# Image fronts in a row ahead of the step loop, statistics of images 8 to 15 spread over later steps, expert folds placed in other steps

**Profile.** One profiled execution on the slowest core, in us unless ns is written; L12 is line 12 of the kernel. 1 busy time (PEld: TensorE's weight loads), 2 busy tenths in 40 slices (PEclk: granted clock), 3 DMA queues, 4 the chain that ended last, 5 costly groups with the idle time before them and its releaser, 6 DMA issues.

```text
span 452.7 us, 9591 instructions
## 1 busy us (share of the span) xinstructions
PE 368.3 (81%) x2688; PEld 268.1 (59%) x2688; DVE 295.2 (65%) x1075; ACT 261.0 (58%) x662; POOL 221.2 (49%) x316
## 2 busy tenths in 40 slices
PE   1667778988989878999777888407999999999875
PEld 1334345666666546666544445205998888888774
DVE  4443557899999988999999655341555555555312
ACT  2333337898888869888766651303455555555403
POOL 1122123437666665666666624330567666666700
PEclk9999989999999999999999998856999999999989
DMA  7012342557656683657451000034233333321168
GB/s 251 7 49 72 89 106 57 164 148 189 170 147 151 159 235 94 185 134 194 116 159 54 26 14 25 24 118 120 66 96 93 95 90 95 95 72 47 48 249 320
DMA packets 43226, 52.33 MB, mean 116 GB/s; under 512 B 8211, under 2 KB 35763, under 8 KB 43027
## 3 DMA queue, kind: packets, MB, share of 16 engines
q1 hardware_dynamic: 38214, 41.01, 33.0%
q0 software_dynamic: 4544, 9.38, 6.2%
q10 hardware_dynamic: 416, 1.33, 1.0%
HBM read 33.74 MB, written 19.76 MB: 118 GB/s over the span
## 4 chain that ended last, share of the span: by engine, by line
DVE 29%; PE 26%; ACT 18%; issue 12%; DMA 6%; POOL 2%; SPq 2%; DVEq 2%; ACTq 1%; POOLq 0%
DVE gT_both L1097 5%; DVE mneg L908 5%; PE PV L1162 4%; ACT rest L751 4%; PE MX L1174 3%; DVE yb L1105 3%; ACT ys L760 3%; PE W L1273 2%; DMA prob<-res 2%; ACT xT L744 2%; PE MX L1140 2%; PE W L1294 2%; DMA slots<-rows,dest 2%; PE W L1295 2%; ACT prob L594 2%
## 5 line engine op out<-in xcount | busy, mean ns | idle before, releaser
L908 DVE TENSOR_REDUCE mneg<-MX 128x2 f32<-128x512 f32 x128 | 84.3, 677 | 9.1 <-PE MX L1140 8.6
L594 ACT ACTIVATE prob<-EX 128x512 f32<-128x512 f32 x128 | 70.9, 598 | 12.2 <-PE EX L1150 10.8
L519 POOL DMA_INDIRECT slots<-rows,dest x64 | 63.3, 988 | 27.2 <-issue 15.4
L1140 PE MATMUL MX<-kst,qst 96*128 96x256 bf16 x256 | 50.1, 279 | 2.6 <-DVE mneg L908 2.4
L1150 PE MATMUL EX<-qst,kst 99*128 99x256 bf16 x256 | 45.9, 274 | 6.0 <-ACT prob L594 4.9
L1409 PE MATMUL W<-w2s,gT_both 128*128 x312 | 42.6, 280 | 2.5 <-DVE yb L1105 1.5
L1409 PEld LDWEIGHTS W<-w2s,gT_both 128*128 128x128 f32 x312 | 38.6, 191 | 8.9 <-issue 7.2
L580 POOL DMA_INDIRECT res<-ys,xt_more x36 | 35.3, 981 | 16.9 <-ACT ys L760 11.4
L1399 PE MATMUL EX<-xT,Ae_both 128*128 128x256 f32 x156 | 41.5, 389 | 0.0
L539 POOL TENSOR_TENSOR parts<-rest,parts 128x512 bf16<-128x512 f32 x16 | 18.6, 1164 | 41.2 <-ACT parts L673 41.0
L1089 DVE COPY Ae_both<-A 128x512 f32 x39 | 16.7, 430 | 32.8 <-PE PV L1399 19.9
(11 more groups left out here) (204 smaller groups left out, 829.2 us busy)
## 6 DMA issues: line engine op xcount, KB each, us to landing
qk_parts<-parts SPq DMA_DIRECT2D x16, 384.0 KB, 3.0
qst<-qk_parts SPq DMA_DIRECT2D x16, 192.0 KB
kst<-qk_parts SPq DMA_DIRECT2D x16, 192.0 KB
xt_more<-slots SPq DMA_DIRECT2D x18, 130.0 KB, 2.1
qst<-qk_parts SPq DMA_DIRECT2D x16, 128.0 KB
kst<-qk_parts SPq DMA_DIRECT2D x16, 128.0 KB
X<-res SPq DMA_DIRECT2D x4, 512.0 KB, 6.6
prob<-res SPq DMA_DIRECT2D x4, 512.0 KB, 7.4
```

The source lines that it names most:

```text
L519: pool.indirect_dma_start(out=slots, out_offset=bass.IndirectOffsetOnAxis(ap=dest[q][:, n, k:k + 1], axis=0), in_=rows[q][:, n, k, :], in_ ...
L594: act.activation(prob[:, h, :, :], EX[h % 2][:], ACT.Exp, scale=SCALE).then_inc(s["ex_ok"], 1)
L908: dve.tensor_reduce(mneg[p][:, 2 * pair:2 * pair + 2, k], MX[c % 2][:], AX.X, ALU.max, negate=True).then_inc(s["mx_ok"], 1)
L1140: mm = pe.matmul(MX[c % 2][:, u, :], stack(qst, b, h, k * P, P), stack(kst, b, h), start=True, stop=True)
```

**Old kernel.**

- median of 3 runs: 456.25 us (456.17 to 458.24)
- the profiled execution: 454.51 us, its span 452.7 us
- TensorE busy: 368.3 us, 81%
- VectorE, ScalarE, GpSimd busy: 65%, 58%, 49%
- chain that ended last: VectorE 29%, TensorE 26%, ScalarE 18%, issue 12%, DMA 6%

**Reference program.**

```python
x = x + _L0_conv_ref(_gn(x), ...)      # group norm; q, k, v; gamma * (v k^T) q + xn
t = _to_tokens(x)                      # 16 images x 256 tokens x 128
t = t + _L1_attn_ref(_ln_t(t), ...)    # 8 heads of 16
t = t + _L1_ffn_ref(_ln_t(t), ...)     # softmax router, top 2 of 8 experts
# expert: h = t @ w1 + b1; silu(h @ wg + bg) * (h @ wv + bv) @ w2 + b2
x = _from_tokens(t, x)
```

**Modification.** The fronts of images 0 to 3 and the second parts of images 0 and 1 leave the loop and are written out ahead of it on each engine, fronts one behind the other, parts of images 0 and 1 between them; the query of these fronts goes to bank EX[0] and the values of images 0 and 1 to bank PV, where both shared W[2] before. The loop begins with step 3 (SyncE's still with step 0), and takes fronts only from image 4 on. The statistics of images 8 to 15 are taken in steps 3 and 4 (four images each), averaged in step 5 in W[1] and scaled in step 6. Folds and their copies go to other places of steps 19 to 21; the loads of weights are issued at other steps. The new functions hold the same instructions as the inline blocks that they replace.

```diff
+LAST_GROUP = RAMP + 1
-EXPERT_AT = (5, 6, 7, 8, 9, 10, 13, 16)
+EXPERT_AT = {2: 2, 3: 3, 4: 6, 5: 9, 6: 12, 7: 16}
+def front(b):
+    return RAMP <= b < B
-def steps(eng, step, last):
+def steps(eng, step, last, first=RAMP - 1):
...
# SyncE
+            load_expert(0)
+            load_expert(1)
-                if t == RAMP:          # b1, bg, bv
+                if t == RAMP + 1:
-                if t == RAMP + 7:      # b2s and the pad rows of the slots
+                if t == RAMP + 4:      # b2s
+                if t == RAMP + 6:      # pad rows
-                if t == RAMP + 10:     # w2s
+                if t == RAMP:
...
# GpSimd
+            group_roots(*GN[1], 1)
+            root_of_t(0)
+            lo_parts(0, 0)
+            root_of_t(1)
+            group_roots(*GN[2], 2)
+            root_of_t(2)
+            lo_parts(1, 1)
+            root_of_t(3)
...
# ScalarE: step
-                if t == B + 5:
-                    folded(4, 5, 6)
                 if live(t - 1):
+                    first_norm(t - 1, o)
...
+                if t == B + 4:
+                    folded(2, 3)
...
-                if t == B + 3:
-                    folded(2, 3)
+                if t == B + 4:
+                    folded(4, 5)
                 if t == B + 5:
-                    folded(7)
+                    folded(6, 7)
# ScalarE: ahead of the steps
             norm_x(0, 0)
             norm_plus_x(0, 0)
+            spare_q, spare_v = EX[0][0:KD, 0, :], PV[:, 0, :]
+            query(0, 0, spare_q)
+            vk_columns(0, 0)
+            rows_of_t(0)
+            norm_x(1, 1)
+            first_norm(0, 0)
+            normed_columns(0, 0)
+            query(1, 1, spare_q)
+            vk_columns(1, 1)
+            norm_plus_x(1, 1)
+            hi_parts(0, 0)
+            norm_x(2, 0)
+            rows_of_t(1)
+            mid_parts(0, 0)
+            values(0, spare_v)
...
# VectorE: step
-                if t + 1 < len(GN):
-                    group_variance(*GN[t + 1], t + 1)
+                if t == LAST_GROUP:
+                    group_variance(*GN[3], 3, W[1][:, 0:2 * (B - GN[3][0])])
-                if t + 1 < len(GN):
-                    group_scales(*GN[t + 1], t + 1)
+                if t == LAST_GROUP + 1:
+                    group_scales(*GN[3], 3)
+                if t in (LAST_GROUP - 2, LAST_GROUP - 1):
+                    lo, hi = GN[3]
+                    channel_stats(*((lo, (lo + hi) // 2), ((lo + hi) // 2, hi))[t - LAST_GROUP + 2])
+                if t == LAST_GROUP - 1:
+                    channel_moments(*GN[3], 3)
+                if t == B + 4:
+                    bias_rows(0)       # after the router's first operations; before: ahead of them
+                if t == B + 5:
+                    bias_columns(0)    # before: at the end of step B + 4
+                    bias_columns(1)
# VectorE: ahead of the steps
+            key_values(0, 0)
+            channel_stats(*GN[1])
+            channel_moments(*GN[1], 1)
+            first_sum(0, 0)
+            group_variance(*GN[1], 1)
+            first_stats(0, 0, iter(()))
+            group_scales(*GN[1], 1)
+            key_values(1, 1)
+            channel_stats(*GN[2])
+            first_sum(1, 1)
+            remainder(0, 0)
...
# TensorE: step
-                if t == B + 5:
-                    fold_whole(6, 7)
...
                 if t == B + 4:         # after weigh of image 15
-                    fold_bias(0, 1, 2, 3)
+                    fold_whole(2, 3)
...
                 if t == B + 4:         # after the router's product
-                    fold_bias(4, 5, 6, 7)
+                    fold_bias(0, 1, 2, 3)
+                if t == B + 5:
+                    bias_to_columns(1)
+                    fold_whole(6, 7)
...
-                if t == B + 3:         # after the output product wo
-                    fold_whole(2)
                 if t == B + 4:
+                    fold_bias(4, 5, 6, 7)
+                    fold_whole(4, 5)
                     bias_to_columns(0)
-                    fold_whole(4)
-                    bias_to_columns(1)
-                    fold_whole(5)
-                if t == B + 3:         # after the third exponential
-                    fold_whole(3)
# TensorE: ahead of the steps
+            key_values(0, 0)
+            query(0, 0, spare_q)
+            value_by_key(0, 0)
+            conv_output(0, 0)
+            group_means(*GN[1], 1)
+            rows_of_t(0, 0)
+            key_values(1, 1)
+            query(1, 1, spare_q)
+            pe.wait_ge(s["c_ld"], 16)
+            normed_columns(0, 0)
+            value_by_key(1, 1)
+            query_keys(0, 0)
+            conv_output(1, 1)
+            values(0, 0, spare_v)
+            rows_of_t(1, 1)
+            key_values(2, 0)
+            query(2, 0, spare_q)
+            value_by_key(2, 0)
+            conv_output(2, 0)
+            rows_of_t(2, 0)
+            key_values(3, 1)
+            query(3, 1, spare_q)
+            group_means(*GN[2], 2)
+            value_by_key(3, 1)
+            normed_columns(1, 1)
+            conv_output(3, 1)
+            query_keys(1, 1)
+            rows_of_t(3, 1)
+            values(1, 1, spare_v)
             steps(pe, step, B + 7)
```

More of the change, by code:

```diff
@@ L130, in pick @@
     return t[:, bass.ds(i, n), :].rearrange("p a n -> p (a n)")
-def steps(eng, step, last):
-    for t in range(last):
+def front(b):
+    return RAMP <= b < B
+def steps(eng, step, last, first=RAMP - 1):
+    for t in range(first, last):
         step(t, t % 2)
@@ L433, in step @@
                                  parts[q][:]).then_inc(s["parts_st"], 16)
-                for e, at in enumerate(EXPERT_AT):
+                for e, at in EXPERT_AT.items():
                     if t == at:
                         load_expert(e)
-                if t == RAMP:
+                if t == RAMP + 1:
                     sp.dma_start(b1c[:], b1.rearrange("e f k -> f e k")).then_inc(s["bgv_ld"], 16)
@@ L446, in step @@
                                  ).then_inc(s["pad_st"], 16)
-                if t == RAMP + 10:
+                if t == RAMP:
                     sp.dma_start(w2s[:], w2.rearrange("e (k f) c -> f e k c", f=P)).then_inc(s["w_ld"], 16)
-            steps(sp, step, B + 5)
+            steps(sp, step, B + 5, 0)
             pad_slots(sp, range(E // 2), "pad_st")
@@ L521, in scatter_rows, with lo_parts, root_of_t @@
                         in_=rows[q][:, n, k, :], in_offset=None).then_inc(s[f"row_st{q}"], 16)
+            def lo_parts(b, q):
+                done(pool, s["mid_ok"], b + 1)
+                done(pool, s["parts_st"], b - 1, 16)
+                pool.tensor_tensor(part(parts[q], 2), halves(rest[q]), part(parts[q], 1),
+                                   ALU.subtract).then_inc(s["lo_ok"], 1)
+            def root_of_t(b):
+                root(b, b % 2, nm1, ve1, rs1, nb1, "nm1_ok", "ve1_ok", "rs1_ok", "nb1_ok", "tn1_ok")
             def step(t, p):
@@ L534, in step @@
                     scatter_rows(t - 7, o, 0)
[L535 to L540, removed]
+                if live(t - 1):
+                    lo_parts(t - 1, o)
                 if live(t - 7):
@@ L556, in step @@
                                        ALU.subtract).then_inc(s["mp2"], 1)
-                if t + 1 < len(GN):
-                    group_roots(*GN[t + 1], t + 1)
+                if t == LAST_GROUP:
+                    group_roots(*GN[3], 3)
                 b, q = t, p
-                if live(b):
+                if front(b):
                     root(b, q, nm1, ve1, rs1, nb1, "nm1_ok", "ve1_ok", "rs1_ok", "nb1_ok", "tn1_ok")
@@ L616, in layer_norm, with first_norm, normed_columns, vk_columns @@
                                    bias=nb[q][:, k:k + 1]).then_inc(s[tn_ok], 1)
+            def first_norm(b, q):
+                layer_norm(b, q, rs1, nb1, tn1[q], "nb1_ok", "tn1_ok", "t2_mm")
+            def normed_columns(b, q):
+                done(act, s["t2_mm"], b + 1)
+                done(act, s["v_mm"], b - 1)
+                act.copy(xnT[q][:], W[0][:, 0:N]).then_inc(s["xnT_ok"], 1)
+            def vk_columns(b, q):
+                done(act, s["vk_mm"], b + 1)
+                done(act, s["out_mm"], b - 1)
+                act.activation(vkz[q][0:KD, :], W[1][0:KD, 0:C], ACT.Copy,
+                               scale=gamma_c).then_inc(s["vk_ok"], 1)
+            def query(b, q, bank):
+                done(act, s["q_mm"], b + 1)
+                act.activation(qz[q][0:KD, :], bank, ACT.Identity, bias=bq_c).then_inc(s["q_ok"], 1)
+            def rows_of_t(b):
+                done(act, s["t1_mm"], b + 1)
+                act.copy(pick(T, TPB * b, TPB), W[2][:, 0:N]).then_inc(s["T_ok"], 1)
+            def hi_parts(b, q):
+                done(act, s["qk_mm"], b + 1)
+                done(act, s["parts_st"], b - 1, 16)
+                act.copy(part(parts[q], 0), halves(W[0])).then_inc(s["hi_ok"], 1)
```

(183 more changed lines are left out.)

75 lines of the change are left out of this document (33 added, 42 removed).

**Outcome.** New time over old: 0.9507, so faster.

The changed kernel takes 435.12 us (median of 10 runs, 431.58 to 437.63), the kernel before 457.44 us (455.67 to 461.0); the ratio is 0.9507 (0.9473 to 0.9542). The forecast was 443.5 us with a range down to 437: the direction was right, the gain is 22.3 us where the forecast's sum had 12.5. The two profiled executions lie nearer to each other, 452.7 against 434.4 us of span, so the traces account for 18.3 us, and the other 4 us lie between single executions and the medians.

What follows compares the result with a forecast made beforehand. It took handing over between engines, no single engine, to bound the opening. Gains of 6.5 us at the opening, 6 at the end and about 0 for loads summed to 12.5 us; forecast 443.5 us, between 437 and 450.

Steps and rivals of the forecast that it cites:

- the opening: From the first product through step 3, less a cost in steps 4 and 5: a net gain of 6.5 us.
- What bounds the opening: Steps 0 to 2: no engine is the limit; the 36.2 us are handing over between engines of one front and second part.
- How much earlier image 0's row maxima start (step 3): End of the opening: image 0's row maxima start at about 42 instead of 44.00 us, 2 us earlier.
- three pairs of a front and a second part: Opening, TensorE: about 8.7 us per pair, 26 us in all, ending at 34 us if TensorE never waited.
- a way to a better time: Opening: denser work could bring TensorE earlier from 1.30 to 0.66 us for the same product; no chance given.
- Step 3 without its front: Step 3 holds no front: about 8.5 of its 14.2 us remain, a gain of 5.5 us.
- The spread statistics: Steps 4 and 5: the statistics of images 8 to 15 return there and cost some 1 us.
- The folds: End of attention: folds 6 and 7 go into TensorE's 4.44 us router wait; a gain of 6 us.
- The loads: Moved loads may meet the row traffic, or leave it: about 0 us.

**Why the prediction was too small.**

The main cause of the measured gain is the opening: with it alone, folds and loads as before, the kernel took 443.06 us against 456.01, ratio 0.9703 (0.9622 to 0.9784). The moved folds add 5.9 us in the trace; with them alone it took 450.38 us against 456.01. In the traces the opening brings 12.8 us, the loads 2.3, later steps give 2.8 back, and the folds bring 5.9: together 18.2 at the last rank. The forecast had 6.5 for the opening, 6 for the folds and 0 for the loads. Its own sum, 12.5 off 456.25, is 443.75 rather than 443.5.

**What bounds the opening: right in part.** The prediction said that no engine is the limit there, but the handing over between engines of one front and one second part. Before, TensorE was busy for 23.27 of the 36.2 us from the first product to image 0's row maxima (rows as stretch, length, busy us of TensorE, weight loads, VectorE, ScalarE, GpSimd, granted clock, DMA):

```profile
7.83:44.00 36.17, 23.27 (x69) 13.27 (x69) 15.51 (x73) 11.70 (x27) 6.32 (x9) 1.00 0.22 65
```

It waited 12.9 us, but 9.5 of them for one thing: VectorE's statistics of the image groups, which stood in its way in each of the three steps (timeline of before):

```profile
11.48 0.60 PE L1119 MATMUL MX<-gagg,cs 128*128 128x6 f32 x2 [2.36 <-DVE gagg L791]
...
21.13 0.57 PE L1119 MATMUL MX<-gagg,cs 128*128 128x8 f32 x2 [2.77 <-DVE gagg L791]
...
35.32 0.61 PE L1119 MATMUL MX<-gagg,cs 128*128 128x16 f32 x2 [4.37 <-DVE gagg L791]
```

The last and longest wait is for images 8 to 15, whose statistics the change takes out of the opening. After, only two such products are left, and neither waits:

```profile
12.47 0.43 PE L1221 MATMUL MX<-gagg,cs 128*128 128x6 f32 x2
...
28.80 0.39 PE L1221 MATMUL MX<-gagg,cs 128*128 128x8 f32 x2
```

The second front now waits 2.38 us for its normalized input instead. With one front more, the stretch takes 26.9 us, 20.0 busy and 6.9 waiting. No run left the statistics where they were, or moved them alone, so what they brought is not separated from the new order of the fronts.

**How much earlier image 0's row maxima start (step 3): the step that failed.** The prediction counted three pairs of a front and a second part at 8.7 us of TensorE each, 26 us in all, added about 8 us of waiting and came to 42, a gain of 2 us. They start at 34.83, a gain of 9.2. TensorE is busy for 20.0 us instead of 26, and waits for 6.9 instead of 8. So 6.0 of the 7.2 us that were missed are TensorE's own time, carried over at the durations of before. The count itself was too small, which hid a part of this: the change puts four fronts and two second parts there, not three pairs. The first front took 5.59 us of TensorE before, and four fronts and two parts would come to about 28 us at those durations (an estimate from this and the 23.27), so the shorter products took some 8 us off TensorE's time.

Those durations did not hold because the new order keeps TensorE busy. It is busy for all of 17.5 to 22.5 us, and from there to 33 us every product takes about half: 0.59 instead of 1.06 us for 256 columns, 0.66 instead of 1.33 for a front's first. The Trainium skill says of this, in TensorE: Matmul & The Clock Gate, under "What's actually happening", that "the default state is throttled, and activity releases the throttle"; the traces agree, with the 0.59 against 1.06 us. The prediction saw the two durations in its own rows and named an earlier change as a way to a better time, but gave it neither a term nor a chance.

Three comparisons show that the rate moves the opening. With short multiplies added in the waits of the kernel before, and its order kept, the maxima came 32.4 us after the first product instead of 36.2, and the kernel took 452.11 us against 456.47, ratio 0.992 (0.9887 to 0.9954). In the kernel before with only the folds moved, whose opening is untouched, some products happened to be short and the maxima came after 34.1. In the changed opening with the loads at their old steps, run with and without the moved folds and the same program up to there, the short products began at 20.0 and at 23.0 us and the maxima came after 25.4 and 26.3. But the rate is not the whole: with the old order mostly at the high rate 32.4 us remain, 5.4 more than the changed opening needs, which had the high rate for less of the way. That part belongs to the new order and the moved statistics together, as far as the added multiplies did not hold real products up. No run had the new order at the low rate throughout. By an estimate, 28 us of TensorE with the 6.9 us of waits as measured would be about 35 us, and less as far as longer products fill the waits; so the forecast's 2 us for the order at the old durations are neither shown nor refuted, and the split of 9.2 us into 3.8 for the rate and 5.4 for the rest is good only for this comparison. The banks of their own don't carry it: with queries and values back in the shared bank the opening took 27.7 us instead of 26.9.

**Step 3 without its front: right in kind, too large.** It was to shrink from 14.2 to 8.5 us (5.7 less, counted as 5.5); it took 10.2, with TensorE waiting 2.27 us at its end for image 1's stacked k. The gain was 3.9.

**The spread statistics: the size met, the reason not shown.** The prediction counted what they cost in the steps that take them, about 1 us, and not what they free in the opening. The lead falls from 13.6 to 12.8 us between the fronts of images 6 and 7, 0.9 us. It falls in step 6, where the last group is scaled, and not in steps 4 and 5 as was said, and no run separates the statistics from the rest of the opening; that the size came out is luck as far as is known.

**The folds: right.** From image 14's output product to the last rank it takes 27.9 us instead of 33.8, with the old opening as with the new: 5.9 us where 6 was said, by the mechanism that was named. Image 15's norm no longer waits for the copies of folds 4 to 6, and folds 6 and 7 fill the router's wait.

**The loads: a term put at about 0, open in the time.** In before, the 910 KB of pad rows and a broadcast of 512 KB are in flight beside a row scatter that lands after 8.08 us, and that step takes 15.4 us instead of 13.0. With the loads moved it takes 13.0; put back alone, the step is 15.1 again. The pad rows by themselves are not enough: the changed kernel issues them between two row scatters, with the broadcast two steps earlier, and that step takes 13.03. The whole time with the loads put back, 436.01 us against the changed kernel's 435.12, ratio 0.9571 (0.9481 to 0.9662) against 0.9507, does not separate, so the 2 to 3 us are the traces' alone.

**What stays open.** Between the front of image 13 and the output product of image 14 the changed trace gives 2.8 us back, more than the 2.3 that the loads brought. Its granted clock there is 0.81 and 0.83 from 221 to 237 us, where before has 1.00 in the same steps; two output products take 1.76 and 1.88 us instead of 1.06. Over all eight traces the loss goes with the clock. In the three where it reads 1.00 over this stretch, the kernel before, that kernel with a fixed count of added multiplies and the changed opening alone, it takes 81.2 to 81.4 us. In the two with one short low stretch, the folds alone and the multiplies tied to the waits, it takes 82.5 and 82.7. In the three that have the changed opening and the folds together, low for longer, it takes 83.9 to 84.4. What makes the clock fall there was not tried. Of the 22.3 us between the medians, the 4 that the two traces do not show stay open too.

**What to carry to other kernels.**

In this kernel a chain of small products between engines had two prices for TensorE, and the order of the work chose between them: ahead of reordering, find in the trace both durations of the same product, and forecast the new stretch once at each. Work of another item put into the gaps of such a chain can shorten it twice, by filling the waits and by the rate, and here it lost the second where the next long wait began. Sort the waits of the old chain by what ended them: here 9.5 of 12.9 us were one engine's statistics, and a change that moves such work is a cause of its own beside the order. Transfers that nobody waits for can still be on the path, through a small scatter beside them; look at a step that is longer than its neighbours before taking the steady step as given.

**What the runs showed of the hardware.**

The same program's products became short at different times: in the changed opening with the loads at their old steps at 20.0 us in one execution and 23.0 in another, which moved image 0's maxima by 0.9 us. In the untouched opening of before, one profiled execution had them long throughout steps 0 to 2 and another had them short from 25.3 us to 29.2 and again from 39.0, 2.1 us apart at the maxima. An opening that lies between the two levels therefore carries an uncertainty of some 2 us that no change of the kernel explains.
